# A causal convolution folded into the input projection of a Mamba block, with the gate's product moved to the end of its front

## The edit

The four taps are multiplied into the input projection once: w_conv[:, k, :] = w_in[:, 0:256] * conv_w[:, k], made and split in hi and lo between the layers, from a broadcast DMA of conv_w. Convolution and projection are then one accumulation of 4 taps x 3 matmuls for each half of the channels, on the normed chunk read at four offsets; norm_hi and norm_lo keep the last three columns of the chunk before in front. ScalarE takes the silu of it straight from PSUM, in step 7. The projection to dt, B and C goes from step 10 to step 8, dt's from 11 to 10, and the product for the gate with its silu from steps 7 and 8 to steps 12 and 13. VectorE's six tap operations and its copy of the tail are gone.

```diff
+PAST = TAPS - 1
...
-FRONT_ACT = ["h", "square", "lnvar", "rstd", "norm", "norm_hi", "xc0", "xc1", "tap0", "tap1", "u", "gate0", "gate1",
-             "skip0", "skip1", "dt_signed", "bc_hi", "bc_mid", "raw0", "abs0", "raw1", "abs1", "dexp", "one_e", "dln"]
-FRONT_DVE = ["centre", "scaled", "norm_lo", "conv0", "conv1", "conv2", "conv3", "conv4", "conv5",
+FRONT_ACT = ["h", "square", "lnvar", "rstd", "norm", "tail_hi", "tail_lo", "norm_hi", "u0", "u1",
+             "skip0", "skip1", "dt_signed", "bc_hi", "bc_mid", "raw0", "abs0", "raw1", "abs1", "dexp", "one_e", "dln",
+             "gate0", "gate1"]
+FRONT_DVE = ["centre", "scaled", "norm_lo",
              "dt_pair", "bc_rest", "bc_low", "lost", "dt_sum", "dt", "dtu"]
-FRONT_PE = ["gcn", "mean", "var", "xc0", "xc1", "z0", "z1", "dbc", "dt0", "dt1"]
+FRONT_PE = ["gcn", "mean", "var", "xc0", "xc1", "dbc", "dt0", "dt1", "z0", "z1"]
...
+        w_conv_hi = place("layer1", "w_conv_hi", [P, TAPS, DI], F32R)
+        w_conv_lo = place("layer1", "w_conv_lo", [P, TAPS, DI], F32R)
+        w_z_hi = place("layer1", "w_z_hi", [P, DI], F32R)
+        w_z_lo = place("layer1", "w_z_lo", [P, DI], F32R)
...
+        norm_hi = place("layer1", "norm_hi", [P, PAST + CW], F32R)
+        norm_lo = place("layer1", "norm_lo", [P, PAST + CW], F32R)
...
+                pool.dma_start(conv_rep, conv_wT[None, :, :].broadcast_to([P, TAPS, DI])).then_inc(late_weights_in, 16)
...
-                    act.wait_ge(late_weights_in, 16 * 11)
-                    nc.scalar.activation(w_in_hi[:, :], w_in_raw, ACT.Copy).then_inc(weights_hi, 1)
+                    act.wait_ge(late_weights_in, 16 * 12)
+                    nc.scalar.activation(w_z_hi[:, :], w_in_raw[:, DI:], ACT.Copy).then_inc(weights_hi, 1)
                     nc.scalar.activation(dt_signed_w, w_dt_raw, ACT.Identity,
                                          scale=dt_rule_c[:, 3:4]).then_inc(weights_hi, 1)
+                    act.wait_ge(w_conv_ready, 1)
+                    nc.scalar.activation(w_conv_hi[:, :, :], w_conv_raw, ACT.Copy).then_inc(weights_hi, 1)
...
                         act.wait_ge(front_act, act_at(f, "norm"))
-                        nc.scalar.activation(norm_hi[:, 0:w], h_s[:, 0:w], ACT.Copy).then_inc(front_act, 1)
-                    if n == 6:
+                        if f >= 1:
+                            act.wait_ge(front_pe, pe_at(f - 1, "z1"))
+                        for part in (norm_hi, norm_lo):
+                            if f >= 1:
+                                nc.scalar.activation(part[:, 0:PAST], part[:, CW:CW + PAST],
+                                                     ACT.Copy).then_inc(front_act, 1)
+                            else:
+                                nc.scalar.activation(part[:, 0:PAST], ident[:, 0:PAST], ACT.Copy,
+                                                     scale=0.0).then_inc(front_act, 1)
+                        act.wait_ge(front_act, act_at(f, "tail_lo"))
+                        nc.scalar.activation(norm_hi[:, PAST:PAST + w], h_s[:, 0:w], ACT.Copy).then_inc(front_act, 1)
+                    if n == 7:
                         for h in range(HALF):
                             act.wait_ge(front_pe, pe_at(f, f"xc{h}"))
-
-                            act.wait_ge(conv_tail, f + 1)
-                            nc.scalar.activation(xc[:, h, TAPS - 1:TAPS - 1 + w], misc[h][:, 0:w],
-                                                 ACT.Copy).then_inc(front_act, 1)
-                        for h in range(HALF):
-                            act.wait_ge(front_act, act_at(f, "xc1"))
-                            nc.scalar.activation(u[par][:, h, 0:w], xc[:, h, TAPS - 1:TAPS - 1 + w], ACT.Identity,
-                                                 bias=conv_b_c[:, h:h + 1],
-                                                 scale=conv_w_c[:, h, TAPS - 1:TAPS]).then_inc(front_act, 1)
+                            nc.scalar.activation(u[par][:, h, 0:w], misc[h][:, 0:w], ACT.Silu,
+                                                 bias=conv_b_c[:, h:h + 1]).then_inc(front_act, 1)
+                        nc.scalar.preload_act_table_set(EXP_LN)
                     if n == 8:
-                        act.wait_ge(front_dve, dve_at(f, "conv5"))
-                        nc.scalar.activation(u[par][:, :, 0:w], u[par][:, :, 0:w], ACT.Silu).then_inc(front_act, 1)
-                        for h in range(HALF):
-                            act.wait_ge(front_pe, pe_at(f, f"z{h}"))
-                            if f >= 2:
-                                act.wait_ge(gated, f - 1)
-                            nc.scalar.activation(gate[par][:, h, 0:w], misc[h][:, 0:w], ACT.Silu).then_inc(front_act, 1)
-                        nc.scalar.preload_act_table_set(EXP_LN)
-                    if n == 9:
-                        act.wait_ge(front_act, act_at(f, "u"))
+                        act.wait_ge(front_act, act_at(f, "u1"))
                         for h in range(HALF):
 
                             if f >= 2:
                                 act.wait_ge(projected, f - 1)
                             nc.scalar.activation(ysum[par][:, h, 0:w], u[par][:, h, 0:w], ACT.Identity,
                                                  scale=skip_c[:, h:h + 1]).then_inc(front_act, 1)
-                    if n == 10:
+                    if n == 9:
                         act.wait_ge(front_pe, pe_at(f, "dbc"))
 
                         nc.scalar.activation(rest_s[0:4 * RANK, 0:w].bitcast(F32R), misc[0][0:4 * RANK, 0:w],
@@ -716,6 +717,13 @@
                         nc.scalar.activation(tb[:, :, 0:w], ta[:, :, 0:w], ACT.Copy, bias=1.0).then_inc(front_act, 1)
                         act.wait_ge(front_act, act_at(f, "one_e"))
                         nc.scalar.activation(gh[:, :, 0:w], tb[:, :, 0:w], ACT.Ln).then_inc(front_act, 1)
+                    if n == 13:
+                        for h in range(HALF):
+                            act.wait_ge(front_pe, pe_at(f, f"z{h}"))
+                            if f >= 2:
+                                act.wait_ge(gated, f - 1)
+                            nc.scalar.activation(gate[par][:, h, 0:w], misc[h][:, 0:w], ACT.Silu).then_inc(front_act, 1)
+                        nc.scalar.preload_act_table_set(EXP_LN)
...
                     dve.wait_ge(x1_stored, (NC + 1) * 16)
+                    dve.wait_ge(late_weights_in, 16 * 12)
+                    nc.vector.tensor_tensor(w_conv_raw, w_in_raw[:, None, 0:DI].broadcast_to([P, TAPS, DI]), conv_rep,
+                                            ALU.mult).then_inc(w_conv_ready, 1)
                     dve.wait_ge(weights_hi, 2)
-                    nc.vector.tensor_tensor(w_in_lo[:, :], w_in_raw, w_in_hi[:, :].bitcast(F32),
+                    nc.vector.tensor_tensor(w_z_lo[:, :], w_in_raw[:, DI:], w_z_hi[:, :].bitcast(F32),
                                             ALU.subtract).then_inc(weights_lo, 1)
                     nc.vector.scalar_tensor_tensor(out=w_dt_pair[:, :], in0=w_dt_raw,
                                                    scalar=dt_rule_c[:, 2:3], in1=dt_signed_w,
                                                    op0=ALU.mult, op1=ALU.add).then_inc(weights_lo, 1)
+                    dve.wait_ge(weights_hi, 3)
+                    nc.vector.tensor_tensor(w_conv_lo[:, :, :], w_conv_raw, w_conv_hi[:, :, :].bitcast(F32),
+                                            ALU.subtract).then_inc(weights_lo, 1)
...
                         dve.wait_ge(front_act, act_at(f, "norm_hi"))
-                        nc.vector.tensor_tensor(norm_lo[:, 0:w], h_s[:, 0:w], norm_hi[:, 0:w].bitcast(F32),
-                                                ALU.subtract).then_inc(front_dve, 1)
-                    if n == 7:
-
-                        dve.wait_ge(front_act, act_at(f, "tap1"))
-                        for k in range(TAPS - 1):
-                            for h in range(HALF):
-                                j = k * HALF + h
-                                if j >= HALF:
-                                    dve.wait_ge(front_dve, dve_at(f, f"conv{j - HALF}"))
-                                nc.vector.scalar_tensor_tensor(
-                                    out=u[par][:, h, 0:w], in0=xc[:, h, k:k + w], scalar=conv_w_c[:, h, k:k + 1],
-                                    in1=u[par][:, h, 0:w], op0=ALU.mult, op1=ALU.add).then_inc(front_dve, 1)
-
-                        dve.wait_ge(front_dve, dve_at(f, "conv5"))
-                        nc.vector.tensor_copy(xc[:, :, 0:TAPS - 1], xc[:, :, w:w + TAPS - 1]).then_inc(conv_tail, 1)
-                    if n == 10:
+                        nc.vector.tensor_tensor(norm_lo[:, PAST:PAST + w], h_s[:, 0:w],
+                                                norm_hi[:, PAST:PAST + w].bitcast(F32), ALU.subtract).then_inc(front_dve, 1)
+                    if n == 9:
 
                         dve.wait_ge(front_act, act_at(f, "bc_hi"))
```

(82 more changed lines are left out.)

## What the kernel has to compute

```python
def _L1_gnn_ref(x, adj, ...):           # layer 2; layer 1 is relu(adj @ item_h + user_h) with a residual
    h = jax.nn.relu(adj @ x @ gcn_w + gcn_b)
    mu = h.mean(-1, keepdims=True)
    var = h.var(-1, keepdims=True)
    h = (h - mu) * lax.rsqrt(var + EPS) * ln_g + ln_b
    return _mamba(h, ...)

def _mamba(h, w_in, conv_w, conv_b, w_xp, w_dt, b_dt, A_log, D_skip, w_out):
    L = h.shape[0]
    xz = h @ w_in
    xc, z = (xz[:, :D_INNER], xz[:, D_INNER:])
    xpad = jnp.pad(xc, ((D_CONV - 1, 0), (0, 0)))
    xconv = sum((xpad[k:k + L] * conv_w[:, k] for k in range(D_CONV))) + conv_b
    u = jax.nn.silu(xconv)
    dbc = u @ w_xp
    dt = jax.nn.softplus(dbc[:, :DT_RANK] @ w_dt + b_dt)
    B = dbc[:, DT_RANK:DT_RANK + D_STATE]
    C = dbc[:, DT_RANK + D_STATE:]
    A = -jnp.exp(A_log)
    dA = jnp.exp(dt[:, :, None] * A[None])
    dBu = dt[:, :, None] * B[:, None, :] * u[:, :, None]
    def step(hst, inp):
        dAt, dBut, Ct = inp
        hst = dAt * hst + dBut
        return (hst, hst @ Ct)
    _, ys = lax.scan(step, zeros, (dA, dBu, C))
    y = ys + u * D_skip
    y = y * jax.nn.silu(z)
    return y @ w_out
```

## Baseline

| | |
|---|---|
| time, median of 3 runs | 3068.06 us (3067.83 to 3069.0) |
| profiled execution: time / span | 3067.31 us / 3065.2 us |
| TensorE matmul busy | 2849.3 us (93%) |
| VectorE busy | 2747.1 us (90%) |
| ScalarE busy | 1789.9 us (58%) |
| GpSimd busy | 812.3 us (27%) |
| mean DMA rate | 270 GB/s |
| mean granted TensorE clock | 0.97 of full speed |

### Profiler output for the unedited kernel

The page is one execution under the profiler, slowest core; times in us unless marked ns, Lnnn a source line. Parts: engine busy times, 40 slices in busy tenths (PEclk is TensorE's granted clock), DMA queues, the critical chain, the costliest instruction groups (busy, mean ns, idle before and its releaser), DMA issues. The chain is left out here.

```text
span 3065.2 us, 29041 instructions
## 1 busy us (share of the span) xinstructions
PE 2849.3 (93%) x9873; PEld 1727.6 (56%) x9873; DVE 2747.1 (90%) x2605; ACT 1789.9 (58%) x2427; POOL 812.3 (27%) x374
## 2 busy tenths in 40 slices
PE   8999999999999999999999999999999999999742
PEld 7888888888888884444444444444444444444421
DVE  7888888888888871399999999999999999999998
ACT  6888888888888870355444444444444544445542
POOL 5100000000000002044444444444444444444444
PEclk9999999999999999999999999999999999999855
DMA  9999999999999999776666667666666766675400
GB/s 340 360 365 377 373 365 378 371 368 378 372 367 378 365 327 325 264 243 235 223 232 231 226 233 243 227 231 225 234 231 236 234 229 223 234 240 195 117 7 7
DMA packets 207432, 828.31 MB, mean 270 GB/s; under 512 B 19186, under 2 KB 79524, under 8 KB 206772
## 3 DMA queue, kind: packets, MB, share of 16 engines
q1 hardware_dynamic: 206612, 825.81, 75.3%
q0 software_dynamic: 672, 0.65, 0.1%
HBM read 816.14 MB, written 10.24 MB: 270 GB/s over the span
## 5 line engine op out<-in xcount | busy, mean ns | idle before, releaser
L1048 PE MATMUL acc<-adjb,node_h 128*128 128x512 f32 (+1 forms) x3120 | 1378.5, 590 | 0.0
L466 POOL TENSOR_TENSOR ysum<-ysum,weighted 128x1024 f32<-128x1024 f32 (+1 forms) x320 | 741.8, 2318 | 1148.7 <-DVE hist L869 1104.1
L804 DVE TENSOR_TENSOR adj_lo<-adjb,adj_hi 128x1536 fp32r<-128x1536 f32 (+1 forms) x520 | 888.5, 1728 | 165.8 <-ACT adj_hi L544 161.3
L1048 PEld LDWEIGHTS acc<-adjb,node_h 128*128 128x128 f32 x3120 | 599.9, 193 | 649.7 <-issue 624.4
L544 ACT ACTIVATE adj_hi<-adjb 128x1536 fp32r<-128x1536 f32 (+1 forms) x520 | 745.6, 1452 | 167.5 <-DMA adjb<-in_adj_main 82.3
L869 DVE TENSOR_TENSOR_SCAN hist<-decay,state,drive 128x512 f32<-128x512 f32 (+1 forms) x640 | 793.2, 1278 | 1.8 <-issue 0.4
L602 ACT ACTIVATE decay<-dt,Aneg_c 128x512 f32<-128x512 f32 (+1 forms) x640 | 419.5, 703 | 331.4 <-DVE hist L869 328.0
L1039 PE MATMUL acc<-adj_hi,item_lo 128*128 128x512 f32 (+1 forms) x1560 | 607.8, 390 | 4.7 <-DVE adj_lo L804 4.2
L1040 PE MATMUL acc<-adj_lo,item_hi 128*128 128x512 f32 (+1 forms) x1560 | 599.9, 385 | 0.0
L1041 PE MATMUL acc<-adj_hi,item_hi 128*128 128x512 f32 (+1 forms) x1560 | 599.9, 385 | 0.0
L884 DVE TENSOR_TENSOR weighted<-hist,c_all 128x1024 f32<-128x1024 f32 (+1 forms) x320 | 378.7, 1183 | 5.7 <-PE c_all L1103 5.6
(11 more groups left out here) (128 smaller groups left out, 1703.9 us busy)
## 6 DMA issues: line engine op xcount, KB each, us to landing
adjb<-in_adj_main SPq DMA_DIRECT2D x988, 768.0 KB, 5.8
adjb<-in_adj_last SPq DMA_DIRECT2D x52, 408.0 KB, 4.2
x_in<-in_x SPq DMA_DIRECT2D x19, 256.0 KB, 6.7
x_dram<-x_s SPq DMA_DIRECT2D x19, 256.0 KB, 6.7
x_in<-x_dram SPq DMA_DIRECT2D x19, 256.0 KB, 4.8
out_rows<-x_in SPq DMA_DIRECT2D x19, 256.0 KB, 5.2
node_h<-in_featT SPq DMA_DIRECT2D x3, 1280.0 KB, 9.2
adjr<-in_adj_rest SPq DMA_DIRECT2D x38, 32.0 KB, 5.4
```

The source lines that it names most:

```text
L466: nc.gpsimd.tensor_tensor(y, y, weighted[m % 2][:, :, 0:w], ALU.add).then_inc(summed, 1)
L804: nc.vector.tensor_tensor(adj_lo[:, slot, :, 0:w], adjb[:, slot, :, 0:w], adj_hi[:, k % SPLIT, :, 0:w].bitcast(F32), ALU.subtract).then_in ...
L1048: ins = nc.tensor.matmul(acc[par][:, 0:w], node_h[:, cols], adjb[:, slot, j, 0:w], start=(t == 0), stop=False)
```

## Timing with the edit

Slower: a run takes 0.69% more time than it did.

The changed kernel takes 3089.11 us (median of 4, 3088.87 to 3090.85), the kernel before 3068.17 us beside it: ratio 1.0069, 95% interval 1.0052 to 1.0087. It is slower by 21 us. The profiled execution spans 3086.8 us against 3065.2.

A forecast was written before the change was run, and what follows sets the result against it. The prediction took a loop of waits through VectorE, the square and TensorE to bound second-layer rounds at 91.1 us. Rounds +3, first front +4, last two -4 to -6 and unseen waits summed to +3: 3071 us, range 3048 to 3095.

The forecast's parts named there:

- slower by over 0.2%: Outcome class for the whole kernel's time against the kernel before; given chance 0.38.
- the middle case: Outcome class for the whole kernel: time within 0.2% of the kernel before; given chance 0.35.
- VectorE sets the round before, TensorE has about 4 us of slack: Second layer, 90.95 us a round: VectorE's scans idle 0.5 us in 700; TensorE idles some 4.1 us a round.
- The totals of 86.6 us a round for VectorE and 89.1 for TensorE: Second layer after the change: VectorE needs some 86.6 us a round; TensorE, by spacing of its operations, 89.1, from 85.
- 24 convolution matmuls at 0.23 us in one step, and a stall of VectorE behind them: Second layer, step 6: grows on TensorE from 6.1 to 10.3 us; VectorE has about 6.5 us of work meanwhile, then stalls.
- A loop of 91.1 us sets the new round: Second layer: step 9's C spread through VectorE to centring (53 us), square (0.8), TensorE (37.5); about 0.2 us more a round.
- The strongest case against, rounds of 89.3 us and 3040 us: Second layer: TensorE stays nearly gapless at 89.3 us a round, 28 us less in all, about 3040 us.
- The ends: Second layer: first front, where TensorE works without scans, costs +4 us; the two last, bound by VectorE, give back 4 to 6.
- +3 for 17 rounds: Second layer: the loop's about 0.2 us more a round, over 17 full rounds, costs +3 us.
- some waits I cannot see: Unnamed waits, given no size of their own, added to the named terms to make the sum +3 us.

## Afterwards

### Why the prediction was right about the changed stage and missed 20 us elsewhere

**The main cause of the outcome.** The kernel got slower by 21 us because the first layer, in which no operation changed, took 20 us longer: the second layer's first product began at 1164.5 us and not at 1144.5. The change removed the 32-byte tile of the taps, and with it item_hi, item_lo and adj_hi, which TensorE reads in 1560 x 3 fp32r matmuls, moved by 32 bytes. The three matmuls of one tile then took 0.699 us and not 0.685 (mean between 200 and 1000 us), with TensorE never idle there and its clock granted in full. Two runs show it from both sides: an unused tile of 32 bytes in the old place brought the changed kernel to 3068.84 us (kernel before: 3067.08 beside it, ratio 1.0005, 0.9996 to 1.0015), and the same tile in the kernel before brought that to 3089.08.

**The step that failed** is the one that the prediction took without a word: that the sum has terms only where the diff has operations. It summed the second layer and left the first out. The forecast was 3071 us, in the range of 3048 to 3095 and no more than 0.1% above the time before; measured was 3089.11, 0.69% above it. The range contained that only because it was wide enough for errors of another kind, and that "slower by over 0.2%" had the highest of the three chances (0.38) and came true was luck: the forecast has no term for what made it so. By what it does have, a kernel 0.06% slower, as it is with the 32 bytes put back (3068.84 us), would have fallen in the middle case.

**VectorE sets the round before, TensorE has about 4 us of slack: right.** In 700 us of the kernel before, VectorE's scans waited 0.5 us and TensorE waited 31.8 us for a drive (the product of dtu and B that feeds a scan). After the change the slack is gone on TensorE (3.8 us of such waits), and VectorE has waits of 4.6 us a round. The totals of 86.6 us a round for VectorE and 89.1 for TensorE came true as well: with the 32 bytes put back the two were busy 1517.0 and 1558.8 us of the 1600 from 1300 us on, which is 86.5 and 88.9 of a round of 91.2.

**24 convolution matmuls at 0.23 us in one step, and a stall of VectorE behind them: right.** They start 0.23 us apart, and VectorE idles 3.60 us behind them and 0.84 us more at the spread of C two steps on. The forecast had placed a stall there, without a size: it had the step at 10.3 us on TensorE (10.27 from spread to spread of C) and about 6.5 us of work for VectorE that does not need TensorE's next spread; the difference is 3.8.

**A loop of 91.1 us sets the new round: right.** Measured is 91.2 us a round. The loop goes from the spread of C in step 9 (TensorE's matmul that copies C's row over 128 partitions) through VectorE to its centring (the subtraction of the mean), over ScalarE's square to the variance product (TensorE's mean of the squares) and back along TensorE. Its legs were forecast at 53, 0.8 and 37.5 us, which add up to 91.3 and not to 91.1; in the trace they are 53.0, 0.7 and 37.5, and neither engine waits for another on its leg. An experiment shows that the loop passes through the centring: with the centring ahead of the gate's product, which had delayed it by 1.33 us, the round went to 89.85 us, and the kernel, with the 32 bytes put back, to 3049.84 us, with the same operations and the same bunching of the matmuls.

**The strongest case against, rounds of 89.3 us and 3040 us: did not happen**, since TensorE does wait at the variance product, 5.9 us in three rounds by its weight load and 4.4 by its matmul. It took another order of two operations to come near it.

**The ends: right, the sum in part by luck.** The first front was to cost 4 us and cost 4.2 (77.8 to 82.0 us between the first two centrings); the last two were to give back 4 to 6 and, with the 32 bytes put back, gave 2.6 and 2.7. The second layer's whole was forecast at +3 us; with the bytes put back the profiled span grew by 2.8 us and the median by 1.8. But the forecast's named terms, +3 for 17 rounds, +4 and -4 to -6, make +1 to +3, and it came to +3 by "some waits I cannot see", of which no run shows any apart from the terms. What filled the place was the 17 rounds themselves, which grew by 4.3 us.

**What stays open** is the rule behind the placement. The changed kernel and four others say what it is not. With all in place the second layer starts at 1144.5 us and the time is 3067.08 us (kernel before), or 1144.1 and 3068.84 (changed kernel with the 32 bytes put back):

| split operands of the first layer | second layer starts | time |
|---|---|---|
| all 32 bytes earlier (the changed kernel) | 1164.5 us | 3089.11 us |
| all 32 bytes later | 1166.5 us | 3089.08 us |
| all 64 bytes later | 1154.1 us | 3076.29 us |
| adj_hi and what is placed behind it 32 bytes later | 1162.5 us | 3085.56 us |
| item_hi, item_lo and the small tiles ahead of them 32 bytes earlier (in the changed kernel) | 1171.6 us | 3095.66 us |

It is not one operand's matter, nor a start on a multiple of 64 bytes alone. A start on a multiple of 128 bytes, which all three operands have in place and the move by 64 takes away, is not ruled out as a part of the rule; alone it does not explain why adj_hi back in its place made the loss larger. Nor does every fp32r product slow down when its operands move: in the second layer, whose fp32r operands moved by 32 bytes too, such matmuls start 0.232 us apart in the kernel before and with everything 32 bytes later. The operands' places against each other, or against what ScalarE, VectorE and the DMA engines touch meanwhile, may both count; that was not separated.

The Trainium skill, page "SBUF — State Buffer", section "SBUF: two separate sides", says that PE, ACT and DVE's dedicated ports never wait on anyone. The Trainium skill, page "TensorE: Matmul & The Clock Gate", section "Step-by-step: what each phase is for", says that loading the next tile's weights takes no SBUF read bandwidth from the running matmul. By these two, neither another engine's accesses nor TensorE's own weight loads would set the pace of the stream. What the runs show is a pace that is not constant: the same instructions took 0.685 or 0.699 us a tile by where their operands lay. No run here removes one of those accesses, so whether one of them is behind it, against these sentences, stays open.

### What to carry to other kernels

Compare the unchanged stages first: find where the first changed operation starts in both traces, and read the difference up to there before anything else. A kernel that places its tiles by hand changes every later address when a small tile goes; keep the hole as an unused tile until the effect of the change is measured, and treat the layout as a variable of its own. When a change moves work from one saturated engine to another, the sum of busy times is not enough: follow the loop of waits through both engines, and the place where it leaves an engine (here a centring behind a 1.42 us product, whose move took 1.34 us from every round) is worth more than the totals.

### What the runs showed of the hardware that was not expected

The pace of a stream of fp32r matmuls of 512 columns, with TensorE never idle and at the full granted clock, depended on the place of its operands in SBUF: from 0.685 us for the three matmuls of a tile, with all in place, to 0.703 us, with the stationary operands 32 bytes away and the moving one adj_hi not. Moves of 32 or 64 bytes made 10 to 27 us over the first layer's 1560 tiles. The float32 products of the second layer, whose operands adjb and node_h did not move, ran at the same pace in both kernels: ten in 4.45 or 4.46 us.
